# Holding GpSimd's scatters and gathers to TensorE's signals in a routed transformer block

**Trace summary.** The page is one execution under the profiler, slowest core; times in us unless marked ns, Lnnn a source line. Parts: engine busy times, 40 slices in busy tenths (PEclk is TensorE's granted clock), DMA queues, the critical chain, the costliest instruction groups (busy, mean ns, idle before and its releaser), DMA issues. The chain is left out here.

```text
span 853.2 us, 14213 instructions
## 1 busy us (share of the span) xinstructions
PE 702.3 (82%) x4861; PEld 438.3 (51%) x4861; DVE 519.7 (61%) x1092; ACT 473.6 (56%) x693; POOL 272.1 (32%) x334
## 2 busy tenths in 40 slices
PE   8989899999999999999888771695068999498743
PEld 7546444444444444444435361574056888386633
DVE  7657888888888888888675731566012222144637
ACT  4422699999888889888474610430034565154211
POOL 6520133323222223333112356005710001533743
PEclk9978899999999999999997996798569999699968
DMA  6846234454444443354000177002234455465422
GB/s 205 209 120 163 82 90 104 134 157 138 139 131 142 135 135 98 85 134 135 16 17 13 60 252 253 25 1 71 102 98 131 146 158 175 141 184 167 120 68 86
DMA packets 73777, 102.78 MB, mean 120 GB/s; under 512 B 15720, under 2 KB 55720, under 8 KB 72620
## 3 DMA queue, kind: packets, MB, share of 16 engines
q1 hardware_dynamic: 63676, 73.23, 30.4%
q0 software_dynamic: 8800, 27.14, 9.8%
q10 hardware_dynamic: 1232, 1.51, 0.6%
HBM read 57.95 MB, written 43.46 MB: 119 GB/s over the span
## 5 line engine op out<-in xcount | busy, mean ns | idle before, releaser
L1124 ACT ACTIVATE probs<-psum 128x1024 f32<-128x1024 f32 x256 | 247.0, 1026 | 51.1 <-PE psum L1336 50.6
L1527 DVE TENSOR_REDUCE max_parts<-psum 128x2 f32<-128x1024 f32 (+2 forms) x160 | 196.0, 1225 | 69.8 <-PE psum L1272 67.9
L1355 PE MATMUL psum<-probs,v_aug 128*32 128x512 f32 (+3 forms) x1536 | 160.9, 507 | 2.7 <-POOL probs L953 2.7
L953 POOL TENSOR_SCALAR_AFFINE_SELECT probs<-probs 128x512 f32<-128x512 f32 (+1 forms) x96 | 80.4, 838 | 227.8 <-ACT probs L1124 205.1
L1336 PE MATMUL psum<-qs,ks 64*128 64x512 f32 (+3 forms) x768 | 137.2, 398 | 11.1 <-ACT over L1050 5.1
L1336 PEld LDWEIGHTS psum<-qs,ks 64*128 64x128 f32 x768 | 66.9, 189 | 108.4 <-ACT probs L1124 67.2
L1874 PE MATMUL psum<-w_all,v_aug 128*128 x316 | 86.6, 398 | 34.5 <-ACT v_aug L1763 33.5
L1973 DVE TENSOR_TENSOR v_aug<-v_aug,psum 128x128 f32<-128x128 f32 x79 | 22.7, 287 | 131.2 <-ACT v_aug L1775 114.7
L1874 PEld LDWEIGHTS psum<-w_all,v_aug 128*128 128x128 f32 x316 | 62.0, 199 | 45.3 <-issue 36.6
L1272 PE MATMUL psum<-km,qs 64*128 64x128 f32 (+2 forms) x608 | 76.0, 324 | 9.1 <-DVE max_parts L1527 4.2
L1727 POOL DMA_INDIRECT h_t<-y_sorted,posi x32 | 31.6, 988 | 131.1 <-DMA y_sorted<-late 105.4
(11 more groups left out here) (226 smaller groups left out, 1078.4 us busy)
## 6 DMA issues: line engine op xcount, KB each, us to landing
late<-x_sorted SPq DMA_DIRECT2D x79, 128.0 KB
y_sorted<-late SPq DMA_DIRECT2D x79, 128.0 KB
x_sorted<-g_rows POOLq DMA_DIRECT2D x7, 1280.0 KB, 6.2
qs<-q_parts SPq DMA_DIRECT2D x62, 128.0 KB
km<-k_parts SPq DMA_DIRECT2D x62, 96.0 KB
km<-k_parts SPq DMA_DIRECT2D x64, 64.0 KB
ks<-k_parts SPq DMA_DIRECT2D x64, 64.0 KB
y_sums<-g_sign SPq DMA_DIRECT2D x16, 256.0 KB, 2.7
```

The lines of the kernel that those rows point to most:

```text
L953: pool.affine_select(out=tile, in_=tile, compare_op=ALU.is_ge, fill=0.0, base=0, pattern=[[0, REP], [0, n], [1, P]], channel_multiplier=-1 ...
L1124: act.activation(to[:, 2 * slot:2 * slot + 2, off:TT], psum[:, banks, off:TT], ACT.Exp, scale=SCALE).then_inc(p_full, 1)
L1355: last = pe.matmul(bank[sum_bank][32 * h:32 * h + 32, off:TT], v_aug[:, at:at + 32], probs[(NSTEP * group + s) % (LAG + 1)][:, h, col:col ...
L1527: dve.tensor_reduce(out=max_parts[:, :, h0:h1, slice(*tiles), slot], in_=psum[:, wide_bank:wide_bank + 2, :].rearrange("p a (s w) -> p (a ...
```

**Starting point.**

| what | value |
|---|---|
| time, median of 3 runs (lowest, highest) | 854.4 us (849.09, 855.09) |
| the profiled execution, and its span | 854.93 us, 853.2 us |
| TensorE busy | 702.3 us (82%) |
| VectorE busy | 519.7 us (61%) |
| ScalarE busy | 473.6 us (56%) |
| GpSimd busy | 272.1 us (32%) |
| DMA share in 500 to 510, 510 to 520, 520 to 530 us | 1.04, 1.09, 0.63 |
| scatters (L626), mean of one | 64, 0.97 us |
| gathers (L1727), mean of one | 64, 0.99 us |
| the chain that ended last: "another core or an unknown queue" | 10% of the span |

**Computes.**

```python
h = _layernorm(x) * (1 + ca) + sa
x = x + ga * attention(h, wq, wk, wv, wo)
h = _layernorm(x) * (1 + cb) + sb

probs = softmax(h @ w_router)
top_w, top_i = top_k(probs, 4)
top_w = top_w / sum(top_w)
cw = zeros((T, E)).at[arange(T)[:, None], top_i].add(top_w)
g = silu(einsum('td,edh->teh', h, we1)) * einsum('td,edh->teh', h, we3)
moe_out = einsum('teh,ehd->td', g * cw[:, :, None], we2)
shared = silu(h @ ws1) * (h @ ws3) @ ws2
out = x + gb * (shared / 5 + moe_out * 4 / 5)
```

**Change tried.** Nothing is computed otherwise. Most of GpSimd's scatters and gathers get a wait in front of them, for a count that a matmul raises: in the scatters of batch 0 for steps of the late attention and the shared expert, in those of batch 1 for one sorted tile for every two scatters, in the gathers of batch 0 for about three tiles for every four gathers, and in those of batch 1 for the steps of the shared expert.

```diff
-                for k in range(1, SCATTERED):
-                    scatter(pool, 0, k)
+
+                scatter(pool, 0, 1)
+                for m in range(DC):
+                    pool.wait_ge(spread, m + 1)
+                    scatter(pool, 0, 2 + m)
+                pool.wait_ge(att_full, 5)
+                scatter(pool, 0, 4)
+                pool.wait_ge(up1_full, 1)
+                scatter(pool, 0, 5)
@@
                         for r in range(TOPK):
                             k = j * TOPK + r
+                            if b == 0:
+                                pool.wait_ge(u_full, min(FIRST_TILES + STORE_LAG // 2 + 3 * k // 4, NTILE))
+                            elif r == 0:
+                                pool.wait_ge(up1_full, min(FRONT + 2 + j, STEPS_S))
+                            elif r == 2:
+                                pool.wait_ge(down_done, FRONT + 1 + j)
                             pool.indirect_dma_start(out=rows[n % NG][:, r, :], out_offset=None, in_=ys[0:(FIRST_TILES, NTILE)[b] * P, :],
@@
-                for k in range(SCATTERED, ROUTES):
-                    scatter(pool, 0, k)
+                def scatters(*some):
+                    for k in some:
+                        scatter(pool, 0, k)
+
+                scatters(6)
+                for m in range(DC):
+                    pool.wait_ge(spread, DC + m + 1)
+                    scatters(7 + 2 * m, 8 + 2 * m)
+                pool.wait_ge(up1_full, 2)
+                scatters(11, 12)
+                pool.wait_ge(up3_full, 2)
+                scatters(13)
+                pool.wait_ge(att_full, 6)
+                scatters(14, 15, 16)
+                pool.wait_ge(down_done, 1)
+                scatters(17)
...
+                pool.wait_ge(up3_full, 4)
+                scatters(23, 24)
+                for c in range(2 * DC):
+                    pool.wait_ge(xt2_full, 2 * DC + c + 1)
+                    scatters(25 + c)
+                pool.wait_ge(down_done, 3)
+                scatters(29)
+                pool.wait_ge(down_done, 4)
+                scatters(30, 31)
                 for k in range(ROUTES):
                     scatter(pool, 1, k)
+                    if k % 2:
+                        pool.wait_ge(u_full, k // 2 + 1)
                 gather(0)
                 gather(1)
```

More of the change, by code:

```diff
@@ L1729, in gather @@
                                 .then_inc(rows_in_s[n % NG], 16)
-                for k in range(SCATTERED, ROUTES):
-                    scatter(pool, 0, k)
+                def scatters(*some):
[13 more added lines that the diff above has]
+                scatters(17)
+                pool.wait_ge(up1_full, 3)
+                scatters(18)
+                pool.wait_ge(up3_full, 3)
+                scatters(19)
+                pool.wait_ge(down_done, 2)
+                scatters(20, 21)
+                pool.wait_ge(up1_full, 4)
+                scatters(22)
+                pool.wait_ge(up3_full, 4)
[7 more added lines that the diff above has]
+                scatters(30, 31)
                 for k in range(ROUTES):
                     scatter(pool, 1, k)
+                    if k % 2:
+                        pool.wait_ge(u_full, k // 2 + 1)
                 gather(0)
```

**Forecast.** TensorE was taken to bound the shared tiles, but to stand still 86.4 us in four waits behind unbroken rows of GpSimd's transfers. Breaking the rows: 854.4 - 17 - 15 - 8 - 12 = 802 us, range 770 to 838.

**Effect.** The kernel now needs 5.6% less time.

| | before | changed | ratio (95% interval) |
|---|---|---|---|
| time, median of 10 runs each | 854.25 us | 805.07 us (801.47 to 806.58) | 0.9436 (0.9408 to 0.9465) |
| span of the profiled execution | 853.2 us | 806.9 us | |
| TensorE, VectorE, ScalarE, GpSimd busy | 702.3, 519.7, 473.6, 272.1 us | 706.4, 520.6, 472.2, 272.5 us | |

A forecast was written before the change was run, and what follows sets the result against it.

The forecast's parts named there:

- each stall: TensorE's four waits, 27.59, 35.84, 7.32 and 15.62 us, together 86.4 us; each said to end when an unbroken GpSimd row ends.
- the third stall: TensorE's wait of 7.32 us from 732 us; breaking the row was to give about 8 us.
- Scatters of batch 1, 17 us: Second stall: GpSimd's 2.5 us a pair sets the pace, tile 16 starts near 638 us instead of 655, 17 us saved.
- Scatters of batch 0, 15 us: First stall, from 507 us: 15 of 27.6 us counted, as it also holds the experts' weight load filling the DMA engines.
- Gathers of batch 0, 8 us: Third stall, from 732 us: breaking the row of gathers gives about 8 us.
- Gathers of batch 1 and the end, 12 us: Fourth stall, from 808 us: about 15 us back, less 3 because the last two gathers wait for half the last product.
- The way to slower: Stalls owed to amount of indirect transfers stay, signals add waits, late last gathers add about 5 us: 866 us; slower 0.06.

**Why the prediction was right, and where its terms were off.**

**The main cause.** While GpSimd issues indirect transfers without a pause, the counts that TensorE raises on its semaphores reach the other engines late, in the worst row 33 us late. Transposes done at 593.4 us were seen by ScalarE and SyncE at 626.32, 4.5 us after the last of 32 scatters. The change puts pauses into the rows, and ScalarE's waits that the traces label "remote", all for counts of TensorE, fall from 95.6 to 23.2 us from 490 us on; TensorE works 15.8 of the 20 us from 600 in which it did nothing. The stages with the new waits are 48.9 us shorter together, against 49.2 us between the medians. With the 32 scatters of batch 1 left out the wait of 35.8 us vanished. With only a quarter of their bytes it was 35.94 us. With the row broken every four scatters by waits for GpSimd's own transfers, the kernel was 21 us faster than before, and with a product on GpSimd in place of each wait 22 us. These four tried the scatters of batch 1. With the waits in front of the gathers taken out of the changed kernel it took 827.49 us, so they bring 17 to 19 us. No run tried the scatters of batch 0 alone; for these the cause is read from the traces.

**The forecast of 802 us against 805.07.** The claim that carried it was that each stall ends when a row ends, that bandwidth does not explain it, and that pauses dissolve it. The last two held. The first held for three of the four: ScalarE, for which TensorE waited, came free 4.1 and 4.5 us behind the row's last scatter (at 535.06 and 626.32) and 3.2 us behind the last gather ahead of a wait (at 823.44), but the third stall (7.32 us) ended at 739.07, while the last gather of its row was still running, since the counts there trickled out inside the row. It was also said that GpSimd would stall soon after TensorE; in the row that begins at 583.43 it stalled after ten transfers. What the prediction could not name, the thing that is held back, is TensorE's counts, and the trace of before had it already: every long "remote" wait is one for a count that a matmul raises.

**Scatters of batch 1, 17 us.** It was said that GpSimd's 2.5 us a pair now set the pace, and tile 16 would come near 638 us instead of 655. The two traces show 17.0 us less for this stage; with the waits in this row alone the kernel took 844.49 us against 859.65, a ratio of 0.984 (0.979 to 0.989). That the two agree so closely is luck: tile 16's transposes began at 658.94 before, not near 655, and in the changed kernel they began 60.5 us behind the row's first scatter, where 638 would be 56.6 us behind it (581.41 before). Both ends were read 4 us early, and the two errors cancel.

**Scatters of batch 0, 15 us.** The size held, 15.0 us, but the reason given for it is not shown. The prediction took 12 of the 27.6 us for the experts' weight load, which fills the DMA engines. ScalarE's wait of 27.67 us is for a count that TensorE raised at 512.58 and that was seen at 535.06, 22.5 us late. In the changed kernel the load is there as before, and a count raised at 519.19, with a DMA share of 1.11 from 518 to 520 us but at the end of a pause of GpSimd, was seen at 519.29. So the load alone does not hold a count up. Whether it adds to the lateness inside a row stays open, as no run took it away. What the changed kernel keeps of this stall looks like late counts again: GpSimd soon falls behind its signals, most of its waits pass at once, and the chain still holds waits of 3.47, 2.30, 2.49 and 6.19 us between 525 and 546 us, 14.5 us in all.

**Gathers of batch 0, 8 us.** The traces show 8.5 us. With the waits in front of the gathers taken out of the changed kernel this stage took 73.48 us instead of 60.53; why that is also 4.4 us more than the 69.04 of the kernel before, no run tells.

**Gathers of batch 1 and the end, 12 us.** This is the term that was mis-sized: 8.6 us. The prediction took back nearly the whole stall of TensorE (15.6 us) less 3 for the held last gathers. But GpSimd's own 32 gathers set the length of this stage, and they went on through most of the stall. They took 52.3 us before, of which one wait for VectorE's combination was 10.0 us, and take 45.1 us now, from the first one's start (751.58) to the last one's end (796.68). That wait is gone, and two new ones for TensorE are 2.9 us. Then 10.2 us of landing, combining and storing follow: 55.3 us, all of the stage. The 3 us for the held last gathers were not paid: the last four follow each other at 0.30 us, and the count that the last two need was there. The sum of stages is otherwise off by the 2.65 us by which the changed kernel's execution came later to its first scatter, ahead of anything that the change touches.

**The way to slower** (866 us) was that the stalls are owed to the amount of indirect transfers and stay. The amount is unchanged and the stalls went, so it fell.

**Other rivals.** The Trainium skill ("Runtime: NRT & Kernel Launch", Instruction fetch mechanics) says that an engine refills its instructions in blocks of 16 KiB through a DMA queue. A refill that is stuck behind the row would look like this too. In the trace of before one block of that size moves at 590.5, ahead of the transposes whose count is late, and none from 595 to 630; SyncE and ScalarE come free at the same 626.32, which a count that both wait for explains and a refill of one engine does not. The Trainium skill ("SBUF — State Buffer", SBUF: two separate sides) also says that GpSimd and VectorE share ports that one of them holds alone. VectorE is idle through the stall, and GpSimd is just as busy in the kernel whose pauses are filled with a product, which has no such stall. So that port is not it here.

**What stays open.** By what path the transfers that GpSimd issues delay TensorE's counts, and why one row holds a count for 33 us while others let them trickle out 1 to 16 us late, no run here tells.

**What to carry to other kernels.**

Where a chain of waits shows "another core", "remote" or "issue" of many microseconds that end soon after a long row of GpSimd's indirect transfers ends, look up which count the waiting instruction needs: in all four stalls here it was one that a matmul had long raised. Break such rows. Four transfers and some 2 us without one were enough, and a wait for GpSimd's own transfers (21 us less) did at least as well as one for TensorE's progress (15 us less), which let rows of ten, eight and six transfers through, since it passes at once while TensorE is ahead. Afterwards a stage that needs all of GpSimd's transfers, 1.25 to 1.27 us each at the least, can be bounded by them, as the last one here (45.1 of 55.3 us).

**What the runs showed of the hardware that was not expected.**

- TensorE's semaphore counts are late beside an unbroken row of indirect transfers: none late in the first three transfers of a row that begins after a pause, then 1.3, 3.3, 5.4 and 7.4 us for counts raised between 587.8 and 590.3, and 32.9 us in a row of 32. They come out 1.8 us after the last transfer of a row of ten and 4.5 us after that of a row of 32. Counts from ScalarE to VectorE inside such a row took 0.03 us, and from VectorE to TensorE 0.05 us.
- The delay does not depend on the bytes: 35.82 us with rows of 1 KB and 35.94 us with rows of 256 bytes, at DMA shares of 0.28 and 0.07.
- An indirect transfer of 128 rows took GpSimd 0.96 us and 0.30 us to the next, for 1 KB rows and for 256-byte rows alike.
- With the DMA engines full (share 1.11 from 518 to 520 us) and GpSimd at the end of a pause of 1.5 us, a count of TensorE was seen after 0.1 us.
